# Layer 2's rows kept by a transfer instead of a ScalarE copy, one logarithm moved, and the order of three engines rewritten

## The chip, the cores and the metric

The kernel runs on 1 core of one Trainium2 chip. The metric is the device time of one execution in microseconds (us). The kernel before takes 1665.41 us, the median of 3 runs (1662.03 to 1665.67).

## What is computed

There are 16 independent samples ("batches" below), each with 512 rows of 256 features `x` and a 512x512 matrix `adj`. Two graph attention layers run one after the other, and their output goes through a gated attention that is biased by the logarithm of `adj`:

```python
# layer 1 (8 heads of 32), then layer 2 (1 head of 256)
def graph_attention(x, bias, W, a_src, a_dst):
    h = einsum('bnd,dhk->bhnk', x, W.reshape(D, H, Dh))
    s = einsum('bhnk,hk->bhn', h, a_src); t = einsum('bhnk,hk->bhn', h, a_dst)
    e = leaky_relu(s[:, :, :, None] + t[:, :, None, :], 0.2) + bias[:, None, :, :]
    return softmax(e) @ h                          # heads side by side
x2 = graph_attention(layer_norm(x,  g1, b1), adj, W1, ...) + x
x3 = graph_attention(layer_norm(x2, g2, b2), adj, W2, ...) + x2
# layer 3, 8 heads of 32
scores = Q @ K.T / sqrt(32) + (a[:, :, None] + c[:, None, :] + b_g) + log(adj + 1e-9)
out = softmax(scores) @ V + x3
```

## The kernel before

Rows lie on 128 partitions, so a 512-row matrix is four tiles. Everything is 32-bit; a transpose is a TensorE product with an identity matrix.

**Stages.** `first` prepares batches 0 and 1; `pair` is the body of a hardware loop of 14 rounds; `final` and `last` finish the last two batches. One round of `pair(n, a, b)` works on three batches at once: layer 3's attention of batch `b`, layer 2 and layer 3's projections of batch `a = b + 1`, and layer 1 of batch `n = b + 2`.

**Layer 3** is 32 units (8 heads times 4 row tiles). For unit `u`, TensorE forms scores (`score_of`, L1729) into one of the four banks of `ring_b`; VectorE adds the logarithm and finds the row's maximum (`biased`, L1284; four buffers `logits`); ScalarE takes exponentials (`exp_logits`, L785); TensorE transposes the four blocks (`turn_probs`, L1737) into another bank of `ring_b`; ScalarE copies them to `turned` (`keep_turned`, L798); and after every eight units TensorE multiplies with the values (`numerators`, L1755). `values_3` (TensorE L1609, VectorE L1270) makes the values, in two halves. `b_back` (L1664), VectorE's `normalised_rows` (L1221) and GpSimd's `attention_residual` (L635, which adds `x3_kept`) end the batch, and SyncE stores it.

**Layers 1 and 2** use the two banks of `ring_a`. Exponentials of `adj` are made by ScalarE (`exp_adjacency`, L683, after `adjacency_maxima` on VectorE, L1170), turned by TensorE (L1561) and copied by ScalarE (`exp_adjacency_turned`, L693). `layer_norm` (VectorE L1142) needs `x2` (batch `a`) or `x_rows` (batch `n`), which SyncE's queue loads. `target_maximum` (L1176) and `factor_rows` (ScalarE L702 to L708), `weights_1` and `weights_2` (VectorE L1215, L1254), and `a_group` (TensorE L1653) and `second_layer` (L1686) follow.

**Kept rows.** Layer 2's output `x3` is overwritten by the next batch while the residual at the end of layer 3 still needs it, so it is copied to `x3_kept`: by ScalarE in `keep_x3` (L738), the first thing in a round. It waits for `out_ready` (GpSimd has read the previous `x3_kept`) and for `rows2_emptied`. `x3_ready` releases the next `second_layer_rows` on VectorE and this round's residual on GpSimd.

**Tables.** ScalarE needs a table load (ACT_TABLE_LOAD) when it goes from exponentials to logarithms (`adjacency_logarithm`, L743, one for each half of `log_adj`) and back, and at the top of the loop.

**Order.** Every engine runs its instructions in the order in which `first`, `pair`, `final` and `last` call these helpers; nothing chooses at run time. The four lists `AF`, `A`, `BF`, `BL`, `Bb` ... (class `Banks`) say in which order banks are filled, and so which read must be over before a fill: a fill waits for the reader of the fill two (`ring_a`) or four (`ring_b`) places ahead of it.

Of the kernel before, what the change touches and what calls it, by code (L numbers as in the profile page):

```python
# [110 lines left out]
def two_gat_layers_then_biased_attention(  # L111
# [34 lines left out]
    with ExitStack() as ctx:  # L146
# [161 lines left out]
        def cols_fill(layer):  # L308
            return [(("cols", layer), "act")]
# [33 lines left out]
        def emptied(name):  # L343
# [9 lines left out]
            + of(0, cols_fill(0) + value_1_fills(0) + value_1_fills(1)) + of(0, g_fills(*range(0, 6)))  # L353
            + of(1, a_feature_fills(0)) + of(0, g_fills(6, 7)) + of(1, st_fill(0))
# [3 lines left out]
            + of(1, g_fills(2)) + of(0, value_2_fills(0) + value_2_fills(1) + g2_fill)  # L358
            + of(1, g_fills(*range(3, 8))),
# [3 lines left out]
            a_back_fills(0, 1) + a_back_fills(2, 3) + a_feature_fills(1) + st_fill(1) + cols_fill(1)  # L363
            + a_feature_fills(0) + g2_fill + value_2_fills(0) + value_2_fills(1) + st_fill(0) + cols_fill(0)
# [3 lines left out]
            a_back_fills(0, 1) + a_back_fills(2, 3) + a_feature_fills(1) + st_fill(1) + cols_fill(1) + g2_fill  # L368
            + value_2_fills(0) + value_2_fills(1),
# [5 lines left out]
            score_fills(*range(0, 4)) + turned_fills(0, 1) + score_fills(4) + value_3_fills(0) + score_fills(5)  # L375
            + turned_fills(2) + value_3_fills(1) + turned_fills(3) + score_fills(6) + turned_fills(4)
            + score_fills(7, 8) + turned_fills(5) + score_fills(9) + turned_fills(6, 7)
            + score_fills(*range(10, 13)) + turned_fills(*range(8, 11)) + score_fills(13) + turned_fills(11, 12)
            + score_fills(*range(14, 18)) + turned_fills(13) + feature_fills + score_fills(18)
            + turned_fills(14, 15) + q_fills + score_fills(19) + turned_fills(16) + score_fills(20) + gate_fill  # L380
            + turned_fills(17) + score_fills(21) + turned_fills(18) + score_fills(22) + turned_fills(19)
            + k_fills + turned_fills(20) + score_fills(23) + turned_fills(21) + score_fills(24, 25)
            + turned_fills(22) + score_fills(26) + turned_fills(23) + score_fills(27) + turned_fills(24, 25)
            + score_fills(28, 29) + turned_fills(26, 27) + score_fills(30, 31) + turned_fills(*range(28, 32))
            + back_fills,
            4, counted("b_filled"), emptied("b"))
        BF = Banks(
            score_fills(*range(0, 4)) + turned_fills(0) + score_fills(4) + turned_fills(1) + value_3_fills(0)
            + value_3_fills(1) + score_fills(5) + turned_fills(*range(2, 5)) + score_fills(*range(6, 10))
            + turned_fills(*range(5, 8)) + score_fills(10) + turned_fills(8) + score_fills(11, 12)  # L390
            + turned_fills(*range(9, 12)) + score_fills(*range(13, 16)) + turned_fills(*range(12, 15))
            + score_fills(16) + feature_fills + score_fills(17) + turned_fills(15) + score_fills(18, 19)
            + q_fills + turned_fills(16) + score_fills(20) + turned_fills(17) + score_fills(21) + gate_fill
            + turned_fills(18) + score_fills(22) + k_fills + score_fills(23) + turned_fills(19, 20)
            + score_fills(24, 25) + turned_fills(21) + score_fills(26) + turned_fills(*range(22, 25))
            + score_fills(*range(27, 30)) + turned_fills(25, 26) + score_fills(30) + turned_fills(27)
            + score_fills(31) + turned_fills(*range(28, 32)) + back_fills,
            4, counted("final_b_filled"), emptied("final_b"), used_once=True, follows=(Bb, Batch(B - 3)))
        BL = Banks(
            value_3_fills(0) + score_fills(*range(0, 4)) + value_3_fills(1) + turned_fills(0, 1)  # L400
            + score_fills(4, 5) + turned_fills(2) + score_fills(6) + turned_fills(3)
            + score_fills(*range(7, 10)) + turned_fills(*range(4, 7)) + score_fills(10) + turned_fills(7)
            + score_fills(11) + turned_fills(8, 9) + score_fills(12, 13) + turned_fills(10) + score_fills(14)
            + turned_fills(11) + score_fills(15) + turned_fills(12) + score_fills(16, 17)
            + turned_fills(*range(13, 16)) + score_fills(18, 19) + turned_fills(16) + score_fills(20)
            + turned_fills(17) + score_fills(21, 22) + turned_fills(18, 19) + score_fills(23) + turned_fills(20)
            + score_fills(24, 25) + turned_fills(21, 22) + score_fills(26) + turned_fills(23)
            + score_fills(27, 28) + turned_fills(24) + score_fills(29) + turned_fills(25, 26)
            + score_fills(30, 31) + turned_fills(*range(27, 32)) + back_fills,
            4, counted("last_filled"), emptied("last"), used_once=True, follows=(BF, Batch(B - 2)))  # L410

        def bank_a(ring, key):
            return ring_a[:, ring.bank(key), :]

# [1766 lines left out]
```

## Time and profile before

| what | us |
|---|---|
| median of 3 runs | 1665.41 |
| the profiled execution | 1665.8 |
| its span (first to last instruction) | 1664.0 |
| TensorE matmul busy | 1463.3 (88%) |
| ScalarE busy | 1185.0 (71%) |
| VectorE busy | 1063.2 (64%) |
| GpSimd busy | 217.9 (13%) |
| granted TensorE clock, mean | 0.958 |

The first 139 us are `first`, then come 14 rounds of `pair`, then `final` and `last`. The busy time of an engine says how much it has to do; what a change is worth is read from the waits, from who ended them, and from the clock in the stretch behind them.

### The profile page before, as it was taken

Reading aid. Unit: us, or ns where it says so; the run is one execution under the profiler, and the core shown is the slowest. Engines: PE = TensorE matmul, PEld = TensorE weight load, DVE = VectorE, ACT = ScalarE, POOL = GpSimd, SP = SyncE. Lnnn points to the kernel's source line nnn. Section 1 sums busy time; section 2 is a strip of 40 time slices with the busy share of each in tenths; the row PEclk is TensorE's granted clock in tenths of the full one; section 3 lists DMA queues with packets and bytes.
Section 4 is the critical chain, followed back from the end, with each engine's and each line's share of the span. In section 5 each row is a group of like instructions: output and inputs, shape, how many; then the busy total and the mean of one; then the engine's idle time right before and its main releaser. Section 6 shows DMA issues by size and latency. Waiting matters only on the chain.

```text
span 1664.0 us, 32748 instructions
## 1 busy us (share of the span) xinstructions
PE 1463.3 (88%) x9680; PEld 922.6 (55%) x9680; DVE 1063.2 (64%) x3190; ACT 1185.0 (71%) x2367; POOL 217.9 (13%) x192
## 2 busy tenths in 40 slices
PE   4787988989898997989989798998989989798977
PEld 2334646466464655656466464745657465565644
DVE  5855566766666686576676656676676667656434
ACT  2327677776776877677786767777687687867777
POOL 1002020111101011110111102011110101111100
PEclk8899999999999999999999999999999999999989
DMA  5004040221403123040322304022140312303030
GB/s 150 13 1 116 21 134 0 71 82 39 114 14 101 38 51 102 20 133 0 88 64 51 102 20 131 2 70 82 28 125 11 92 50 51 102 20 96 21 97 13
DMA packets 62163, 104.67 MB, mean 63 GB/s; under 512 B 14614, under 2 KB 32918, under 8 KB 62134
## 3 DMA queue, kind: packets, MB, share of 16 engines
q1 hardware_dynamic: 61030, 103.78, 23.7%
q10 hardware_dynamic: 1104, 0.53, 0.1%
q8 instruction: 15, 0.25, 0.1%
q14 instruction: 14, 0.11, 0.0%
HBM read 44.44 MB, written 8.39 MB: 32 GB/s over the span
## 4 chain that ended last, share of the span: by engine, by line
issue 71%; PE 11%; POOL 9%; ACT 5%; DVE 3%; POOLq 0%; DMA 0%; SPq 0%; ACTq 0%; DVEq 0%
POOL q_lo L604 2%; POOL x L626 2%; POOL rstd L597 2%; ACT logits L785 1%; DVE probs_a L1215 1%; PE ring_b L1737 1%; PE heads_a L1653 1%; PE ring_a L1609 1%; POOL k_lo L604 1%; ACT turned L798 1%; PE heads_b L1755 1%; POOL ac_parts L612 1%; PE ring_b L1707 1%; POOL qk_f L635 1%; PE heads_a L1686 1%
## 5 line engine op out<-in xcount | busy, mean ns | idle before, releaser
L785 ACT ACTIVATE logits<-logits,row_max 128x512 f32<-128x512 f32 x512 | 367.4, 721 | 78.3 <-DVE row_max L1284 77.0
L1284 DVE CUSTOM_DVE_ANT_0 logits<-ring_b,log_adj 128x512 f32<-128x512 f32 x512 | 341.7, 686 | 103.1 <-issue 50.1
L1737 PE MATMUL ring_b<-ident,logits 128*128 128x128 f32 x2048 | 308.3, 284 | 85.2 <-ACT logits L785 76.4
L798 ACT ACTIVATE turned<-ring_b 128x512 f32<-128x512 f32 x512 | 289.5, 593 | 94.7 <-PE ring_b L1737 93.9
L1737 PEld LDWEIGHTS ring_b<-ident,logits 128*128 128x128 f32 x2048 | 248.2, 145 | 163.8 <-issue 57.7
L1215 DVE SCALAR_TENSOR_TENSOR probs_a<-ring_a,fc_cols,exp_adj_t 128x512 f32<-128x512 f32 x480 | 327.8, 743 | 12.1 <-PE ring_a L1629 12.1
L1653 PE MATMUL heads_a<-probs_a,v 128*32 128x512 f32 x1024 | 257.3, 623 | 13.8 <-ACT heads L732 6.8
L1729 PE MATMUL ring_b<-k_stack,q_stack 100*128 100x512 f32 x512 | 231.4, 489 | 31.3 <-DVE v L1270 29.2
L1653 PE MATMUL heads_a<-probs_a,fc_cols 128*32 128x512 f32 x1024 | 257.2, 623 | 0.0
L1729 PEld LDWEIGHTS ring_b<-k_stack,q_stack 100*128 100x128 f32 x512 | 96.4, 196 | 86.7 <-DVE v L1270 42.0
L1653 PEld LDWEIGHTS heads_a<-probs_a,v 128*32 128x32 f32 x1024 | 54.1, 112 | 134.1 <-issue 85.2
L1755 PE MATMUL heads_b<-turned,v 128*32 128x256 f32 x2048 | 124.5, 384 | 2.1 <-ACT turned L798 2.1
L604 POOL TENSOR_TENSOR q_lo<-qk_f,q_hi 128x512 fp32r<-128x512 f32 x32 | 41.0, 1284 | 618.8 <-ACT q_hi L768 618.8
L1686 PE MATMUL heads_a<-v,probs_a 128*128 128x258 f32 x480 | 116.1, 384 | 0.0
L1755 PEld LDWEIGHTS heads_b<-turned,v 128*32 128x32 f32 x2048 | 64.4, 111 | 78.2 <-issue 42.6
L785 ACT ACTIVATION_READ_ACCUMULATOR logits<-logits,row_max 128x1 f32 x512 | 100.1, 196 | 0.0
L1262 DVE RECIPROCAL recip<-heads_a 128x1 f32<-128x1 f32 x60 | 10.1, 169 | 139.0 <-PE heads_a L1686 139.0
L1686 PEld LDWEIGHTS heads_a<-v,probs_a 128*128 128x128 f32 x480 | 88.4, 190 | 17.2 <-issue 6.2
L635 POOL TENSOR_TENSOR qk_f<-qk_f,x_kept 128x512 f32<-128x512 f32 x32 | 40.2, 1279 | 428.1 <-DVE qk_f L1221 428.1
L1221 DVE TENSOR_TENSOR qk_f<-ring_b,recip_b 128x512 f32<-128x512 f32 x32 | 20.7, 686 | 99.0 <-PE ring_b L1664 99.0
L1609 PE MATMUL ring_b<-wv,feat_b 128*128 128x256 f32 x256 | 72.9, 437 | 0.2
L732 ACT ACTIVATE heads<-heads_a 128x512 f32<-128x512 f32 x64 | 37.5, 587 | 37.8 <-PE heads_a L1653 37.7
(130 smaller groups left out, 2176.0 us busy)
## 6 DMA issues: line engine op xcount, KB each, us to landing
adj_rows<-in_adj_dram SPq DMA_DIRECT2D x16, 1024.0 KB, 6.3
log_adj<-in_adj_dram SPq DMA_DIRECT2D x32, 512.0 KB, 3.5
q_stack<-q_hi SPq DMA_DIRECT2D x128, 128.0 KB, 2.3
k_stack<-k_hi SPq DMA_DIRECT2D x128, 128.0 KB, 2.4
x_rows<-in_x_dram SPq DMA_DIRECT2D x16, 512.0 KB, 6.0
q_stack<-q_lo SPq DMA_DIRECT2D x64, 128.0 KB, 2.4
k_stack<-k_lo SPq DMA_DIRECT2D x64, 128.0 KB, 2.4
out_dram<-qk_f SPq DMA_DIRECT2D x16, 512.0 KB, 3.5
```

The costliest lines, as they stand in the source:

```text
L604: ins = pool.tensor_tensor(low[:, m, :], qk_f32[:, m, :], high[:, m, :].bitcast(F32), ALU.subtract)
L635: pool.tensor_tensor(out_rows[:, rows, :], out_rows[:, rows, :], x3_kept[:, rows, :], ALU.add).then_inc(out_ready, 1)
L785: nc.scalar.activation(tile, tile, ACT.Exp, bias=row_max[:, it, h:h + 1], scale=-1.0, accum_out=row_sum[:, it, h:h + 1]).then_inc(probs_b_ ...
L798: nc.scalar.activation(turned[:, n % TURNED, :, t * P:(t + 1) * P], bank_b(ring, ("turned", u)).rearrange("p (j i) -> p j i", i=P), ACT.Co ...
L1215: nc.vector.scalar_tensor_tensor(probs_a[:, (p + 1) % 2, k, jt, :], bank_a(ring, ("g", h)), fc_cols[:, 0, jt, 32 + h:33 + h], turned_exp[: ...
L1284: nc.vector.tensor_tensor_reduce(logits[:, u % LOG_BUFS, :], bank_b(ring, ("score", u)), log_adj[:, it, :], -1.0, FAR, ALU.add, ALU.min, r ...
L1609: mm = nc.tensor.matmul(as_rows(bank)[:, t, :], features[:, k, it * P:(it + 1) * P], w[:, k, :], start=(k == 0), stop=(k == KT - 1))
L1653: mm = nc.tensor.matmul(heads_a[c:c + DH, :], stationary, probs_a[:, (p + 1) % 2, k, jt, :], start=(jt == 0), stop=(jt == IT - 1), tile_po ...
L1686: mm = nc.tensor.matmul(heads[:, 0:D + 2], probs[:, jt, it * P:(it + 1) * P], v2[:, jt, :], start=(jt == 0), stop=(jt == IT - 1))
L1729: nc.tensor.matmul(bank_b(ring, ("score", u)), q_stack[0:STACK, h, it * P:(it + 1) * P], k_stack[0:STACK, h, :], start=True, stop=True).th ...
L1737: mm = nc.tensor.transpose(bank_b(ring, ("turned", u))[:, jt * P:(jt + 1) * P], logits[:, u % LOG_BUFS, jt * P:(jt + 1) * P], ident[:])
L1755: mm = nc.tensor.matmul(heads_b[32 * g:32 * g + 32, tiles[0] * P:(tiles[1] + 1) * P], v3[:, jt, h * DH:(h + 1) * DH], turned[:, (4 * hf + ...
```

## The change

Five things change. (1) `keep_x3` leaves ScalarE. It is a transfer on SyncE's queue, at the top of each round, ahead of the loads of `adj_rows` and `x_rows`; `x3_ready` now counts 16 for a transfer. (2) In `pair`, ScalarE takes the second half's logarithm behind `exp(0)` and the first half's behind the last `keep(31)`, where it stood ahead of `exp(31)`; `final` begins with the logarithm and ends with one. In `first` the logarithm stands behind `a_heads(n, 2)`. (3) ScalarE's, (4) VectorE's and (5) TensorE's calls are put in another order in all four stages, and the lists of fills with them. No other instruction is added or taken away but table loads. `exp_adjacency(n, a)` goes on ScalarE from behind `a_features(A, a, 1)` to behind `keep(9)`, with `adjacency_maxima(n, ...)` on VectorE taken apart and moved back accordingly. The core of the diff:

```diff
@@ SyncE @@
+            def keep_x3(b):
+                sp.wait_ge(out_ready, b.count(IT // 2))
+                sp.wait_ge(rows2_emptied, b.count(IT, IT))
+                sp.dma_start(x3_kept[:], x3[:]).then_inc(x3_ready, 16)
...
             def round_of(ring, n, a, b, into, following, source):
+                keep_x3(b)
                 if n is not None:
                     sp.wait_ge(exp_adj_ready, a.count(IT, IT))
                     load_adj(source)
...
@@ ScalarE @@
-            def keep_x3(b):
-                act.wait_ge(out_ready, b.count(IT // 2))
-                act.wait_ge(rows2_emptied, b.count(IT, IT))
-                nc.scalar.activation(x3_kept[:], x3[:], ACT.Copy).then_inc(x3_ready, 1)
...
@@ TensorE, pair @@
+                score(0)
                 a_back(A, a, (0, 1))
-                score(0)
                 score(1)
+                a_back(A, a, (2, 3))
                 score(2)
                 score(3)
-                a_back(A, a, (2, 3))
                 turn(0)
-                turn(1)
                 score(4)
                 values_3(Bb, b, 0)
+                turn(1)
+                turn(2)
                 score(5)
-                turn(2)
-                values_3(Bb, b, 1)
                 turn(3)
-                score(6)
                 a_features(A, a, a, 1)
                 turn(4)
+                score(6)
                 source_and_target(A, a, 1)
+                values_3(Bb, b, 1)
                 score(7)
...
@@ ScalarE, pair @@
                 factor_rows(A, a, n, 0)
+                keep(9)
+                exp_adjacency(n, a)
                 exp(11)
                 factor_columns(A, a, 0)
                 keep(10)
+                exp(12)
                 exp_adjacency_turned(A, a, n)
```

Where ScalarE's round begins, before (the first row is the copy's table load, L785 are exponentials, L743 the logarithm):

```order
L738 ACT_TABLE_LOAD
L738 ACTIVATE x3_kept<-x3 128x1024
L67 ISA
L785 ACTIVATE logits,row_sum<-logits,row_max 128x512
L67 REGISTER_ALU
L785 ACTIVATE logits,row_sum<-logits,row_max 128x512
L67 REGISTER_ALU
L785 ACTIVATE logits,row_sum<-logits,row_max 128x512
L742 ISA
L743 ACT_TABLE_LOAD
L743 ACTIVATE log_adj<-log_adj,eps 128x1024
```

and after, where L783 are the exponentials and L741 is the logarithm:

```order
L783 ACT_TABLE_LOAD
L783 ACTIVATE logits,row_sum<-logits,row_max 128x512
L740 ISA
L741 ACT_TABLE_LOAD
L741 ACTIVATE log_adj<-log_adj,eps 128x1024
L67 REGISTER_ALU
L783 ACT_TABLE_LOAD
L783 ACTIVATE logits,row_sum<-logits,row_max 128x512
```

The copy is gone, and one exponential instead of three stands ahead of the logarithm.

Where ScalarE's round ends, before (L732 and L804 copy heads, L798 keeps turned blocks):

```order
L743 ACT_TABLE_LOAD
L743 ACTIVATE log_adj<-log_adj,eps 128x1024
L731 REGISTER_ALU
L732 ACTIVATE heads_1<-heads_a 128x512
L63 REGISTER_ALU
L794 REGISTER_ALU
L798 ACTIVATE turned<-ring_b 128x4x128
L67 REGISTER_ALU
L785 ACT_TABLE_LOAD
L785 ACTIVATE logits,row_sum<-logits,row_max 128x512
```

and after (L796 keeps turned blocks, L802 copies the heads of layer 3):

```order
L796 ACTIVATE turned<-ring_b 128x4x128
L63 REGISTER_ALU
L796 ACTIVATE turned<-ring_b 128x4x128
L740 REGISTER_ALU
L741 ACT_TABLE_LOAD
L741 ACTIVATE log_adj<-log_adj,eps 128x1024
L801 REGISTER_ALU
L802 ACTIVATE feat_a<-heads_b 128x512
```

No exponential stands behind the logarithm any more, and the table load between them is gone.

VectorE behind the normalisation of `x2` (first row), before. L1170 are the maxima of `adj_rows`, BN_STATS is the layer norm that reads `x_rows`, L1270 the second half of the values:

```order
L1161 TENSOR_SCALAR heads_1<-x2,mean_var,rstd 128x256 x4
L1167 ISA
L1169 ISA
L1170 TENSOR_REDUCE neg_adj_max<-adj_rows 128x1 x4
L1142 BN_STATS stats<-x_rows 128x6 x4
...
L1150 TENSOR_SCALAR var_eps<-mean_var 128x4
L63 REGISTER_ALU
L1176 TENSOR_REDUCE t_max<-ring_a 1x1
...
L1270 TENSOR_TENSOR v3<-ring_b,bv 128x512
```

and after (L1279 is `biased`, L1265 the values):

```order
L1156 TENSOR_SCALAR heads_1<-x2,mean_var,rstd 128x256 x4
L1131 ISA
L1137 BN_STATS stats<-x_rows 128x6 x4
...
L1278 MEMSET waited 128x1
L1279 ISA logits,row_max<-ring_b,log_adj 128x512
...
L1156 TENSOR_SCALAR qk_f32<-x_rows,mean_var,rstd 128x256 x4
L1184 TENSOR_TENSOR g_hl<-fc_rows,g_hl 1x512
L63 REGISTER_ALU
L1265 TENSOR_TENSOR v3<-ring_b,bv 128x512
```

The maxima are gone from this place (they stand between units 7 and 12), so the instruction that reads `x_rows` comes right behind the normalisation, and unit 5 behind it.

## Rows read from the trace of the kernel before

**Rows 1.** Busy time by stretch: two rounds, then a dense part.

```profile
core 0: us, PE busy (x) PEld busy (x) DVE busy (x) ACT busy (x) POOL busy (x), PEclk, DMA share, GB/s
539.30:639.20 99.90, 91.18 (x605) 58.28 (x605) 65.65 (x199) 74.21 (x149) 13.51 (x12) 0.95 0.24 64
639.20:737.50 98.30, 88.30 (x605) 56.61 (x605) 65.66 (x199) 74.08 (x150) 13.50 (x12) 0.98 0.25 65
557.00:625.00 68.00, 66.96 (x456) 42.94 (x459) 46.45 (x127) 50.52 (x110) 6.44 (x5) 0.99 0.14 34
```

**Rows 2.** Waits in the 14 rounds: us in total, times, longest.

```profile
PE ring_b L1737 <- ACT logits L785: 67.9, 29, 3.5
...
ACT L738 <- POOL qk_f L635: 43.5, 13, 3.4
...
PE ring_b L1729 <- DVE v L1270: 29.2, 14, 4.6
```

**Rows 3.** Line 738: durations in ns (least, median, most), first and last start.

```profile
L738 ACT ACTIVATE x_kept<-x x15: 1042/1057/1061, 139.2 to 1528.3; 128x1024 f32<-128x1024 f32 x15
L738 ACT ACT_TABLE_LOAD  x14: 1283/1283/1283, 137.9 to 1429.1; - x14
```

**Rows 4.** Timeline, top of a round: start, us, engine, line, [idle before].

```profile
533.97 1.09 PE L1664 MATMUL ring_b<-ident,feat_a 128*128 128x128 f32 x8
...
534.66 1.29 DVE L1221 TENSOR_TENSOR qk_f<-ring_b,recip_b 128x512 f32<-128x512 f32 x2 [5.46 <-PE ring_b L1664]
...
535.43 2.51 POOL L635 TENSOR_TENSOR qk_f<-qk_f,x_kept 128x512 f32<-128x512 f32 x2 [24.65 <-DVE qk_f L1221]
...
538.04 1.28 ACT L738 ACT_TABLE_LOAD   x1 [3.34 <-POOL qk_f L635]
...
540.30 0.70 ACT L785 ACTIVATE logits<-logits,row_max 128x512 f32<-128x512 f32 x1
...
541.23 1.81 PE L1737 MATMUL ring_b<-ident,logits 128*128 128x128 f32 x8 [3.44 <-ACT logits L785]
...
543.82 1.15 ACT L743 ACTIVATE log_adj<-log_adj,eps 128x1024 f32<-128x1024 f32 x1
```

**Rows 5.** The page: exponentials and kept blocks; busy us, mean ns, idle before.

```profile
L785 ACT ACTIVATE logits<-logits,row_max 128x512 f32<-128x512 f32 x512 | 367.4, 721 | 78.3 <-DVE row_max L1284 77.0
...
L798 ACT ACTIVATE turned<-ring_b 128x512 f32<-128x512 f32 x512 | 289.5, 593 | 94.7 <-PE ring_b L1737 93.9
```

**Rows 6.** Timeline, later in that top: the x_rows load and the values wait.

```profile
540.71 0.37 SPq L488 DMA_DIRECT2D x_rows<-in_x_dram  x1
...
548.70 2.46 DVE L1170 TENSOR_REDUCE neg_adj_max<-adj_rows 128x1 f32<-128x512 f32 x4
...
555.05 0.86 PE L1729 MATMUL ring_b<-k_stack,q_stack 100*128 100x512 f32 x2 [1.89 <-DVE v L1270]
```

**Rows 7.** The page: x_rows loads, KB each, us from issue to landing.

```profile
x_rows<-in_x_dram SPq DMA_DIRECT2D x16, 512.0 KB, 6.0
```

**Rows 8.** Two stretches of transfers (columns of rows 1): stack moves alone, loads of adj_rows.

```profile
526.00:529.00 3.00, 1.12 (x9) 0.22 (x10) 0.80 (x2) 2.97 (x6) 0.00 (x0) 1.00 0.90 199
542.00:544.00 2.00, 2.00 (x7) 1.81 (x8) 0.82 (x6) 1.97 (x4) 1.02 (x1) 0.50 0.98 375
```

**Rows 9.** Timeline, middle: exponentials of adj turned, then copied.

```profile
578.12 1.04 PE L1561 MATMUL ring_a<-ident,probs_a 128*128 128x128 f32 x8
...
578.76 1.09 ACT L693 ACTIVATE exp_adj_t<-ring_a 128x512 f32<-128x512 f32 x2 [2.22 <-PE ring_a L1561]
```

**Rows 10.** Timeline, end of the round: second table load and what follows.

```profile
624.98 1.28 ACT L785 ACT_TABLE_LOAD   x1
...
627.22 1.11 PE L1737 MATMUL ring_b<-ident,logits 128*128 128x128 f32 x4 [1.55 <-ACT logits L785]
```

**Rows 11.** Timeline of ScalarE at the end of final and start of last.

```profile
1590.08 1.28 ACT L743 ACT_TABLE_LOAD   x1
...
1609.00 0.72 ACT L785 ACTIVATE logits<-logits,row_max 128x512 f32<-128x512 f32 x1 [6.16 <-DVE row_max L1284]
```

More of the change, by code:

```diff
@@ L1003, in final @@
-                exp(23)
-                exp(24)
+                keep(15)
+                exp(17)
+                exp(18)
+                keep(16)
+                exp(19)
+                b_features(BF, b)
+                keep(17)
+                keep(18)
+                keep(19)
+                exp(20)
+                exp(21)
+                exp(22)
+                q_or_k(BF, b, a, b, "q")
+                exp(23)
+                keep(20)
+                gate_rows(BF, b, a)
+                keep(21)
@@ L1018, in final @@
                 exp(31)
-                keep(28)
                 keep(29)
@@ L1052, in last @@
                 exp(10)
-                exp(11)
                 keep(8)
                 keep(9)
+                exp(11)
                 exp(12)
@@ L1956, in pair @@
                 score(28)
+                score(29)
                 group(1, 3)
                 numerators(Bb, b, 2)
-                score(29)
+                score(30)
+                turn(26)
+                score(31)
                 g(7)
-                turn(26)
                 turn(27)
-                score(30)
                 group(2, 0)
@@ L1967, in pair @@
                 group(2, 3)
-                score(31)
                 turn(28)
@@ L2012, in final @@
                 turn(7)
-                values_2(AL, a, (0,))
+                turn(8)
                 score(10)
-                turn(8)
                 values_2(AL, a, (1,))
+                score(11)
+                turn(9)
+                score(12)
                 numerators(BF, b, 0)
+                score(13)
                 second_layer(AL, a, (0,))
-                score(11)
-                score(12)
-                turn(9)
+                turn(10)
+                score(14)
+                turn(11)
@@ L2048, in final @@
-                queries_or_keys(BF, b, "k", wk)
-                score(23)
-                turn(19)
+                turn(17)
+                numerators(BF, b, 1)
+                score(20)
+                turn(18)
+                score(21)
+                turn(19)
+                score(22)
+                score(23)
+                queries_or_keys(BF, b, "q", wq)
                 turn(20)
                 score(24)
+                gates(BF, b)
+                turn(21)
+                turn(22)
@@ L2086, in last @@
                 score(3)
-                values_3(BL, b, 1)
+                score(4)
                 turn(0)
                 turn(1)
-                score(4)
                 score(5)
+                score(6)
                 turn(2)
-                score(6)
                 turn(3)
+                turn(4)
+                turn(5)
+                values_3(BL, b, 0)
+                values_3(BL, b, 1)
                 score(7)
@@ L2141, in last @@
                 turn(25)
+                score(30)
                 turn(26)
-                score(30)
                 score(31)
```

510 lines of the change are left out of this document (238 added, 272 removed).

## The prediction

> **What bounds the kernel now.** I read the busy time by stretch first. The copies of line 738 start at 139.2 and 1528.3 us with 14 rounds between them, so a round takes 1389.1 / 14 = 99.2 us [rows 3]. Two neighbouring rounds take 99.90 and 98.30, with TensorE busy for 91.18 and 88.30 and VectorE and ScalarE for 66 and 74 [rows 1]. TensorE is the engine to watch, idle for 8.7 and 10.0 us of a round. The granted clock is 0.95 and 0.98, where half speed (1.2 GHz) stands for 0.5 and full speed (2.4 GHz) for 1.0; a stretch at 1.2 GHz does half its work, so it costs (1 - 0.95) x 99.9 = 5.0 and (1 - 0.98) x 98.3 = 2.0 us. The work at full clock is then 91.18 - 5.0 = 86.2 and 88.30 - 2.0 = 86.3: the same. **A round is 86.2 us of TensorE work, about 9.4 of waits and 2.0 to 5.0 of low clock.** The change leaves the 86.2 alone.
>
> The waits, read second, say where the 9.4 lies. In the 14 rounds TensorE waits 67.9 us for exponentials before a transpose (L1737) and 29.2 for the values before a score (L1729), while ScalarE waits 43.5 us at line 738 for GpSimd [rows 2]. From 557 to 625 TensorE is busy for 66.96 of 68.00 us [rows 1]: no order can give anything there, it can only break it. So the timeline of the rest, third. At the top, `b_back` starts at 533.97, call it t = 0. GpSimd adds the residual from 535.43 for 2.51 us; only then ScalarE's table load (538.04) and the copy can run, and the first exponential starts at 540.30. TensorE waits 3.44 us for it, until 541.23 [rows 4]. At 555.05 it waits 1.89 us for VectorE's values [rows 6], and at 627.22 1.55 us for the exponential behind a table load of 1.28 [rows 10].
>
> **The change, part by part.**
>
> *The copy leaves ScalarE.* 16 copies of 1.06 us and, at line 738, 14 loads of 1.28 [rows 3], and above all the 3.34 us wait for GpSimd in front of them [rows 4]. The load stays, since an exponential now stands first, but it runs while ScalarE has nothing to do. VectorE's normalised rows end at 534.66 + 1.29 = 535.95 [rows 4], unit 0 follows at once (it is moved ahead of `first_layer_rows`), 0.7 later exp(0) can start: t = 2.7 instead of 6.3.
>
> *The logarithm behind exp(0).* 1.28 + 1.15 + 1.28 = 3.7 us (loads as in rows 3, the logarithm as at 543.82 in rows 4) now stand between exp(0) and exp(1), so exp(1) starts at 2.7 + 0.7 + 0.2 + 3.7 = 7.3, against 7.0 before (one exponential of 0.72 behind exp(0) [rows 5]). The gain of 3.6 us reaches exp(0) alone; but the load and logarithm that used to come at t = 8.6 (543.82 less 1.28) are then done, and from exp(3) on ScalarE is about 3 us ahead.
>
> *The logarithm behind keep(31).* One load less, and the exponential that ends the wait of 1.55 us [rows 10] has none before it. The load and the logarithm, 2.4 us, run beside the last products, where ScalarE waits for TensorE anyway. I take all 1.55 as gone, and with it the low clock behind it. Loads in all: five in each round, now four, so 14, and one more in the stages outside.
>
> The Trainium skill, page "ScalarE: Activation LUTs", section "What ACT_TABLE_LOAD costs", counts about 2.66 us for a switch, the load and a drain. Here the activation starts 1.3 us after the load does, so the trace does not show the drain. With the page's figure the 15 loads would be 40 us of ScalarE's time instead of 19, and the sum would still go by TensorE's waits.
>
> *The transfer.* It stands on SyncE's queue between the store and the load of `adj_rows`, and the load of `x_rows` comes behind both. It moves 512 KB. The trace has no such transfer. The nearest rows: the stack moves, memory to memory in the chip too, run at 199 GB/s, loads of `adj_rows` at 375 [rows 8]. That bounds it at 2.6 and 1.4 us; I take 2.6, as the stack moves are the same kind. By itself it is hidden: its readers come 30 us later or more. But `x_rows` is issued at t = 6.7 and lands 6.0 later, at 12.7 [rows 6, 7]; now at 12.7 + 2.6 = 15.3. VectorE used to need it at t = 17, behind the four maxima at 548.70 [rows 6]; with the maxima moved away it asks for it at t = 12, stands still for 3 us, and behind that instruction are queued unit 5, `target_maximum` and unit 6. For them wait TensorE's values (their bank is that of score 5), and ScalarE's factor rows.
>
> *The order.* I followed the three lists from t = 0 with durations of the trace, an exponential at 0.72 and a kept block at 0.59 or a little less behind one another [rows 5]. TensorE's waits in the new order come out as: 1.0 for the second `a_back` (VectorE now does unit 0 first); 2.4 in five small ones, for exp(2), exp(4) and banks; 3.0 for the second half of the values, because of `x_rows`; 1.4 around turn(6), for factor rows; and 1.4 in the transposes of the exponentials of `adj`. That last one is new: today ScalarE is idle there for 2.22 us and waits for TensorE [rows 9], afterwards `exp_adjacency` stands directly in front, and copies begin 2 us late for the two banks. Sum 9.2, against about 9.4 now. Behind this point TensorE runs without a wait to the end of the round in my working. So in plain waits the order gives little; it shifts them forward and makes the end dense. What it gives is the clock: with no wait between t = 45 and the end, no low stretch there. I take 2.0 us, the smaller of the two values that the rounds show, and keep 5.0 as the upper end. Then a round is 86.2 + 9.2 + 2.0 = 97.4, so 1.8 less, 14 x 1.8 = 25 us.
>
> *Outside the loop.* `final` has load, logarithm, load at 1590.08 in front of its last exponentials, 3.7 us on a path on which TensorE has little else: I count 3.0. In `last` ScalarE idles 6.16 us before its first exponential [rows 11]; the values no longer stand ahead of unit 0, of which I count 1.9. The copy leaves `last`, 1.1, and `final`'s top gains 1.0. Together 7. `first` is reordered by few places: 0, between -3 and +3.
>
> Sum: 25 + 7 = 32 from 1665.8, the profiled execution's time; the median is 0.4 below it. **Forecast 1633 us.**
>
> The transfer's price decides a third of the waits, so it is weighed once more. The rows give 199 GB/s for the stack moves. The Trainium skill, page "DMA: Bandwidth & Descriptors", section "Where 436 GB/s comes from", has the 435 GB/s of the fabric as the limit of such transfers; then it would be an estimated 1.2 us, the wait 1.4 shorter and the sum 1633 - 14 x 1.4 = 1613. The stack moves do not agree with it.
>
> **The rivals.**
>
> *The clock stays up (or the x_rows wait is small).* For it: the end of the round is dense. Against: a wait of 3 us remains at the top, and behind such a wait the clock is 0.50 now [rows 4, 8]. The clock's 2.0 us gone: 95.4, 3.8 x 14 = 53, and 7: 1605. The transfer at the rate of the loads (1.4 us in place of 2.6) gives 1.2 x 14 = 17 less than the forecast, 1616.
>
> *The top gives nothing.* Waits stay as worked out, but as many low stretches as now follow them, half of 2.0 + 5.0: 86.2 + 9.2 + 3.5 = 98.9, 0.3 x 14 = 4, and 7: 1655. For it: waits of the same size at the same place. Against: the one at the end is gone.
>
> *Slower: ScalarE is late for the turned adjacency.* the maxima of `adj_rows` are ready at 548.70 + 2.46 = 551.16, 27 us before TensorE turns their exponentials at 578.12 [rows 6, 9]; afterwards the exponentials end 0.5 us before, in my working, and `factor_rows`, `keep(9)` and the four exponentials are queued in one line in front of it. If ScalarE arrives 3 us later than worked out, TensorE waits 3 more and runs 1.7 at low clock: 102.1, 2.9 x 14 = 41 more, less 7: 1700. It decides from 2.3 us of lateness (99.7 a round, which the 7 us outside just pay). Against: ScalarE has 2.3 us less to do in a round.
>
> *The change does nothing of the sort, since another wait ended the top:* exp(0) then starts as late as now. Against it stands the row of 3.34 us, which names GpSimd. I give it no share of its own; it ends near 1655.
>
> **The numbers.** Forecast 0.50 (its own range 1620 to 1648), clock stays up or a quick transfer 0.18, the top gives nothing 0.20 (1648 to 1668), slower 0.12. A measurement of this kernel tells apart about 0.2%, 3.3 us. Faster: 0.50 + 0.18 + 0.13 = 0.81; within: 0.06; slower: 0.13. The range that leaves out about 2 in 10 reaches from the clock's rival at 1605 to the upper part of the third case: 1604 to 1660.
>
> **What would show it.** Right: exp(0) starts 2.7 us after `b_back`; no table load in front of exp(31); no TensorE wait from 45 us behind `b_back` to the next; VectorE waits 2 to 4 us for the transfer of `x_rows`; rounds of 97 to 98 us, with a clock of 0.98. Wrong: a wait of TensorE over 2 us for ScalarE's copies of the turned adjacency, the clock under 0.97 in the mean round, or VectorE not waiting for `x_rows` at all.

## The result and the profile after

The kernel after takes 1573.66 us (median of 4 runs, 1570.03 to 1575.73), against 1664.94 for the kernel before in the same session: a ratio of 0.945, 95% interval 0.944 to 0.947. That is 91 us faster. The forecast was 1633 with a range of 1604 to 1660, so the direction held, the size did not: a third of the gain was forecast, and the time lies 30 us below the low end.

The page after, its head and its clock line:

```profile
span 1568.2 us, 32776 instructions
PE 1423.6 (91%) x9680; PEld 891.6 (57%) x9680; DVE 1066.4 (68%) x3190; ACT 1158.0 (74%) x2336; POOL 218.2 (14%) x192
PEclk9999999999999999999999999999999999999999
```

ScalarE is busy 27 us less, VectorE and GpSimd about as long as before; TensorE is busy 40 us less, though it does the same products: the mean clock went from 0.958 to 0.989, so fewer of them are slow. Busy time by stretch, the view of [rows 1], of two neighbouring rounds and of the second half of the first (the columns are those of rows 1):

```profile
602.30:695.90 93.60, 88.45 (x610) 56.53 (x606) 65.93 (x198) 72.52 (x146) 13.48 (x11) 0.98 0.27 74
695.90:789.00 93.10, 87.43 (x610) 55.32 (x606) 65.94 (x198) 72.52 (x146) 13.49 (x11) 1.00 0.27 74
640.00:695.90 55.90, 54.89 (x412) 31.77 (x410) 37.78 (x99) 41.17 (x88) 6.42 (x5) 1.00 0.28 67
```

A round takes 93.1 to 93.6 us where it took 98.3 and 99.9, and its second half, 56 us long, holds 1.0 us in which TensorE does nothing. The waits of TensorE from the first `b_back` to the end of the loop (total us, times, longest), and VectorE's for `x_rows`, the view of [rows 2]:

```profile
PE ring_b L1604 <- DVE row_max L1279: 32.1, 26, 2.1
DVE stats L1137 <- DMA x_rows<-in_x_dram: 31.0, 13, 2.6
...
PE ring_a L1556 <- ACT exp_adj_t L697: 13.1, 13, 1.0
...
PE ring_a L1668 <- DVE x L1235: 11.3, 13, 0.9
...
PE ring_b L1732 <- ACT logits L783: 9.8, 24, 0.5
```

TensorE's waits for exponentials (L1737 before, L1732 now) fell from 65.0 us, in the same 13 rounds of the kernel before, to 9.8. The largest is now that of `values_3` (L1604), which the wait for `x_rows` on VectorE causes for the most part (`e8` below leaves 6.8 us of it). The top of a round, the view of [rows 4]:

```profile
602.26 1.09 PE L1659 MATMUL ring_b<-ident,feat_a 128*128 128x128 f32 x8
603.01 1.28 ACT L783 ACT_TABLE_LOAD   x1
604.89 0.72 ACT L783 ACTIVATE logits<-logits,row_max 128x512 f32<-128x512 f32 x1 [0.60 <-DVE row_max L1279]
605.56 1.09 PE L1668 MATMUL ring_a<-ident,heads 128*128 128x128 f32 x8 [0.87 <-DVE x L1235]
607.02 1.15 ACT L741 ACTIVATE log_adj<-log_adj,eps 128x1024 f32<-128x1024 f32 x1
607.54 0.55 SPq L534 DMA_DIRECT2D x_kept<-x  x1
608.38 0.38 SPq L488 DMA_DIRECT2D adj_rows<-in_adj_dram  x1
609.20 0.58 SPq L484 DMA_DIRECT2D x_rows<-in_x_dram  x1
616.14 1.41 DVE L1137 BATCH_NORM_STATS2 stats<-x_rows 128x6 f32<-128x256 f32 x4 [2.60 <-DMA x_rows<-in_x_dram]
619.01 2.80 PE L1604 MATMUL ring_b<-wv,feat_b 128*128 128x256 f32 x8 [2.11 <-DVE row_max L1279]
```

`exp(0)` starts 2.6 us after `b_back` where it took 6.3, and the wait of 3.44 us is gone. The transfer (L534) is issued 5.3 us after `b_back`, and VectorE stands 2.6 us for `x_rows`.

**Where the 91 us went.** Both profiled executions, cut at the starts of `b_back`. They are 95.7 us apart, as the profiled one of the kernel after is its fastest (1570.03):

| stretch | before | after | difference |
|---|---|---|---|
| up to the first `b_back` | 237.5 | 229.1 | -8.4 |
| 13 rounds | 1285.7 | 1212.3 | -73.4 |
| `final` | 79.6 | 71.4 | -8.2 |
| `last` | 53.6 | 47.9 | -5.7 |

A round became 5.65 us shorter: TensorE's idle time in it fell by 3.6 (9.29 to 5.68) and its busy time by 2.0, and of its time at 1.2 GHz, 6.6 us, 0.5 are left. That is not to say that the low clock cost 2.0. Slow products also fill time in which TensorE would have waited, so rounds of one kernel that differ in the clock can be equally long. Here is a round of the kernel before with 6.8 us at 1.2 GHz, as long as the one of 98.30 in [rows 1] that has 3.4:

```profile
732.10:830.40 98.30, 89.69 (x610) 57.83 (x606) 65.66 (x198) 74.07 (x148) 13.47 (x11) 0.97 0.24 65
```

and two rounds of `e11` (below), with none and with 3.4:

```profile
903.00:998.80 95.80, 87.94 (x609) 55.27 (x605) 65.56 (x198) 72.11 (x146) 13.48 (x11) 1.00 0.27 72
519.70:615.50 95.80, 89.29 (x610) 56.60 (x606) 65.57 (x198) 72.11 (x146) 13.47 (x11) 0.98 0.27 72
```

In the kernel after, the two rounds with one low stretch (at 1.2 GHz) are 0.2 to 0.4 us longer than the mean of the others. Only 5 of the 13 rounds of the kernel before are longer than 98.3: they take 99.9 us. They have a third low stretch, at the dense end of the round behind the wait of 1.55 us. That is 1.6 us in 5 of 13 rounds, 0.6 in the mean: the part of the 5.65 that these comparisons put down to the low clock. For the rest, the waits and the order are left.

### The profile page after: what moved, and what is told of

Same layout as the page of the kernel before. It is cut to its first block, busy times and chain, and to the rows that moved or that the text cites. A ratio compares the mean times of both kernels' runs of the same rounds, so it can differ in the third digit from the quotient of the medians.

```text
span 1568.2 us, 32776 instructions
## 1 busy us (share of the span) xinstructions
PE 1423.6 (91%) x9680; PEld 891.6 (57%) x9680; DVE 1066.4 (68%) x3190; ACT 1158.0 (74%) x2336; POOL 218.2 (14%) x192
## 4 chain that ended last, share of the span: by engine, by line
issue 70%; PE 11%; POOL 10%; ACT 4%; DVE 3%; DMA 1%; POOLq 1%; SPq 0%; ACTq 0%; DVEq 0%
POOL x L630 2%; POOL q_lo L608 2%; POOL rstd L601 2%; PE heads_a L1648 1%; ACT logits L783 1%; POOL qk_f L639 1%; PE ring_a L1604 1%; DVE probs_a L1210 1%; PE ring_b L1702 1%; PE ring_b L1732 1%; POOL k_lo L608 1%; POOL ac_parts L616 1%; ACT turned L796 1%; PE ring_a L1576 1%; PE heads_b L1750 1%
## 5 line engine op out<-in xcount | busy, mean ns | idle before, releaser
L783 ACT ACTIVATE logits<-logits,row_max 128x512 f32<-128x512 f32 x512 | 366.2, 719 | 69.6 <-DVE row_max L1279 67.2
L1279 DVE CUSTOM_DVE_ANT_0 logits<-ring_b,log_adj 128x512 f32<-128x512 f32 x512 | 344.2, 688 | 106.6 <-issue 75.3
L796 ACT ACTIVATE turned<-ring_b 128x512 f32<-128x512 f32 x512 | 289.7, 594 | 130.2 <-PE ring_b L1732 129.3
L1732 PE MATMUL ring_b<-ident,logits 128*128 128x128 f32 x2048 | 293.7, 276 | 16.2 <-ACT logits L783 11.3
L1732 PEld LDWEIGHTS ring_b<-ident,logits 128*128 128x128 f32 x2048 | 239.0, 141 | 93.5 <-issue 25.3
L1648 PE MATMUL heads_a<-probs_a,v 128*32 128x512 f32 x1024 | 247.1, 603 | 3.4 <-ACT heads L736 1.7
L1648 PE MATMUL heads_a<-probs_a,fc_cols 128*32 128x512 f32 x1024 | 247.0, 602 | 0.0
L1724 PEld LDWEIGHTS ring_b<-k_stack,q_stack 100*128 100x128 f32 x512 | 92.9, 191 | 46.0 <-issue 19.7
L1604 PE MATMUL ring_b<-wv,feat_b 128*128 128x256 f32 x256 | 66.5, 405 | 39.4 <-DVE row_max L1279 39.4
L783 ACT ACTIVATION_READ_ACCUMULATOR logits<-logits,row_max 128x1 f32 x512 | 99.7, 195 | 0.0
L1604 PEld LDWEIGHTS ring_b<-wv,feat_b 128*128 128x128 f32 x256 | 48.0, 196 | 61.8 <-DVE row_max L1279 56.1
```

Source lines behind the costliest of these rows:

```text
L783: nc.scalar.activation(tile, tile, ACT.Exp, bias=row_max[:, it, h:h + 1], scale=-1.0, accum_out=row_sum[:, it, h:h + 1]).then_inc(probs_b_ ...
L796: nc.scalar.activation(turned[:, n % TURNED, :, t * P:(t + 1) * P], bank_b(ring, ("turned", u)).rearrange("p (j i) -> p j i", i=P), ACT.Co ...
L1279: nc.vector.tensor_tensor_reduce(logits[:, u % LOG_BUFS, :], bank_b(ring, ("score", u)), log_adj[:, it, :], -1.0, FAR, ALU.add, ALU.min, r ...
L1604: mm = nc.tensor.matmul(as_rows(bank)[:, t, :], features[:, k, it * P:(it + 1) * P], w[:, k, :], start=(k == 0), stop=(k == KT - 1))
L1648: mm = nc.tensor.matmul(heads_a[c:c + DH, :], stationary, probs_a[:, (p + 1) % 2, k, jt, :], start=(jt == 0), stop=(jt == IT - 1), tile_po ...
L1724: nc.tensor.matmul(bank_b(ring, ("score", u)), q_stack[0:STACK, h, it * P:(it + 1) * P], k_stack[0:STACK, h, :], start=True, stop=True).th ...
```

## The experiments

All were run on the chip beside the kernel before. The table has, for each, the median, the ratio to before with its interval, and, from its trace, the mean of the 13 rounds between the first and the last `b_back` of the loop: length, TensorE's busy and idle time, and low, the time at 1.2 GHz. `e1` to `e4` and `e11` start from the kernel before, the others from the one after.

| kernel | median | ratio (95%) | round | busy | idle | low | `final` | `last` |
|---|---|---|---|---|---|---|---|---|
| before | 1664.9 | 1 | 98.90 | 89.61 | 9.29 | 6.6 | 79.6 | 53.6 |
| e1 transfer | 1644.8 | 0.988 (0.986-0.989) | 97.58 | 89.71 | 7.86 | 5.5 | 78.5 | 52.1 |
| e2 logarithm | 1627.8 | 0.978 (0.976-0.980) | 96.75 | 89.35 | 7.41 | 6.8 | 74.7 | 51.9 |
| e3 both | 1609.7 | 0.966 (0.965-0.968) | 95.58 | 88.65 | 6.92 | 3.4 | 76.3 | 50.3 |
| e4 e3, maxima moved | 1619.4 | 0.972 (0.971-0.974) | 96.25 | 89.03 | 7.22 | 3.2 | 76.4 | 50.0 |
| e11 e4, x_rows first | 1612.1 | 0.968 (0.966-0.969) | 95.92 | 88.90 | 7.03 | 2.6 | 76.5 | 49.9 |
| after | 1573.7 | 0.945 (0.944-0.947) | 93.26 | 87.58 | 5.68 | 0.5 | 71.4 | 47.9 |
| e5 copy back | 1605.5 | 0.964 (0.962-0.965) | 95.59 | 89.46 | 6.13 | 6.6 | 72.6 | 52.9 |
| e6 logarithm back | 1605.2 | 0.964 (0.963-0.966) | 95.53 | 87.93 | 7.59 | 0.5 | 73.0 | 47.9 |
| e7 transfer last | 1570.1 | 0.943 (0.941-0.945) | 92.92 | 87.42 | 5.51 | 0 | 72.9 | 47.9 |
| e8 x_rows first | 1541.2 | 0.926 (0.924-0.927) | 91.18 | 87.49 | 3.70 | 0 | 71.4 | 47.9 |
| e9 transfer, x_rows | 1545.4 | 0.928 (0.927-0.930) | 91.18 | 87.48 | 3.70 | 0 | 71.3 | 49.0 |
| e10 e8, turned first | 1532.8 | 0.921 (0.920-0.923) | 90.48 | 87.48 | 3.00 | 0 | 71.4 | 47.9 |

**One part at a time, on the kernel before.** The transfer alone, which puts the same `keep_x3` on SyncE as the kernel after:

```diff
@@ SyncE, round_of @@
+                keep_x3(b)
                 if n is not None:
@@ ScalarE: pair, final, last @@
-                keep_x3(b)
```

> The kernel before, with the copy of layer 2's rows as a transfer at the top of SyncE's round, and ScalarE's three calls of it gone; every other call stands where it stood. Theory A (the waits that the change removes add up, and the low clock goes with them): exp(0) starts 3 us earlier, TensorE's wait of 3.4 us at the top falls under 1, the rounds take 96 to 96.5 us, 1620 to 1630 us in all. Theory B (the parts give nothing without the new order, since VectorE is the next to be late at the top): the wait before the score of unit 7 grows from 1.9 to 4 us, the rounds take 98.5, 1652 to 1660 us.

The logarithm of the first half behind the last kept block alone:

```diff
@@ ScalarE, pair (final likewise) @@
-                adjacency_logarithm(a, 0)
                 a_heads(n, 2)
...
                 keep(31)
+                adjacency_logarithm(a, 0)
                 b_heads(b, 1)
```

> The kernel before, with the first half's logarithm moved behind keep(31) in the loop and in final. Nothing else. Theory A: the 1.55 us wait before the last transpose goes and the low clock behind it too, 1.6 to 3 us a round, with 3 us more in final: 1620 to 1640 us. Theory B: the logarithm ends later than the products, b_heads waits for it, and what is gained is given back: 1658 to 1668 us.

And both:

> The kernel before with both, the transfer and the logarithm behind keep(31). Theory A: the two gains add, within 10 us, so 1585 to 1610 us, with the clock above 0.98. Theory B: 1645 to 1660 us.

Measured: -20, -37 and -55 us; the two add up. `e1` lies between its two theories, `e2` and `e3` in the range of theory A, though the clock of `e3` is 0.972, not above 0.98. Their rows in the waits, first of the transfer alone, then of the logarithm alone:

```profile
PE ring_b L1736 <- ACT logits L787: 26.4, 23, 1.6
PE ring_b L1728 <- DVE v L1269: 22.7, 12, 1.9
PE ring_b L1728 <- ACT turned L800: 14.1, 12, 1.2
```

```profile
PE ring_b L1737 <- ACT logits L785: 43.1, 12, 3.6
PE ring_b L1729 <- DVE v L1270: 24.0, 12, 2.4
```

With the transfer the wait for exponentials loses its 3.4 us at the top and keeps that of 1.6 at the end, and a new one of 1.2 for kept blocks (L1728) takes back part: the front of the round is tight behind it. With the logarithm moved it is the reverse, 12 waits of 3.6 at the top and none at the end. So each edit removes exactly the wait that the prediction named for it. With both, 36 of the 91 us are left. They belong to the rest of the change: the second half's logarithm behind `exp(0)`, and the order of the three engines with the lists of fills.

**What of the order?** The maxima of `adj_rows` and `exp_adjacency` moved in the old order, with everything else as in `e3`:

```diff
@@ against e3, VectorE and ScalarE @@
-                adjacency_maxima(n, 0)
-                adjacency_maxima(n, 1)
-                adjacency_maxima(n, 2)
-                adjacency_maxima(n, 3)
                 layer_norm(n, 0)
...
+                adjacency_maxima(n, 0)
                 unit(8)
+                adjacency_maxima(n, 1)
                 unit(9)
...
-                exp_adjacency(n, a)
                 keep(4)
...
                 keep(9)
+                exp_adjacency(n, a)
```

> As e3, and exp_adjacency(n, a) on ScalarE behind keep(9) with the four adjacency maxima on VectorE at units 8 to 12 as in the changed kernel; TensorE's order and the fills are those of before. Theory A: the wait of 1.9 us before the score of unit 7 goes as well, but VectorE now waits for x_rows as in the changed kernel: 1575 to 1595 us, near the changed kernel's 1574. Theory B (TensorE's new order is what pays): not below 1620 us.

Measured: 10 us slower than `e3`, at the edge of theory B. Waits of `e4`:

```profile
DVE stats L1141 <- DMA x_rows<-in_x_dram: 38.4, 12, 4.5
PE ring_b L1728 <- ACT turned L800: 27.2, 25, 1.4
PE ring_b L1728 <- DVE v L1269: 26.9, 12, 3.3
```

Moved away, the maxima no longer cover the time of the load, and VectorE stands 3.2 us a round (38.4 / 12). The queue is also fuller than in the kernel after: `x_rows` lands 8.0 us after its issue here, 8.2 in `e3` and 7.5 in `e2`, which has no transfer. In all three the load of `log_adj` for the logarithm at the end of the round falls right ahead of the store (in `e3` at 618.69, the store at 619.81), in the kernel after 5.2 us ahead of it. To see whether that hides a gain, `e11` loads `x_rows` first (the edit of `e8` below):

> The kernel e4 (old order of TensorE; transfer, logarithm behind keep(31), adjacency maxima and exponentials late) with x_rows loaded first and the transfer last. Theory A: VectorE's 3.2 us wait for x_rows goes, TensorE's 2.2 us wait before the score of unit 7 with it, and the low clock behind: 1580 to 1595 us. What then lies above the same queue order in the changed kernel (1541 us) is TensorE's order. Theory B: the waits for kept blocks in front of scores hold it at 1605 to 1620 us.

It takes 7 of the 10 us back and is still no better than `e3`, as theory B had it. So the moved maxima are worth nothing by themselves. What is left between `e11` and `e8` (below), which have the same order of the queue, is worth 71 us: TensorE's new order and the fills, the other moves on ScalarE and VectorE, and the second half's logarithm behind `exp(0)`. Which of these does it was not taken apart.

**One part undone, in the kernel after.** The copy back on ScalarE, first in the round (no transfer):

```diff
@@ against after: SyncE, then ScalarE in pair, final and last @@
-                keep_x3(b)
                 if n is not None:
...
+                keep_x3(b)
                 exp(0)
```

> The changed kernel with the copy on ScalarE again, first in each round, no transfer. Theory A (waits and low clock add up in any order): exp(0) starts 3.6 us later, the logarithm is behind it, and TensorE waits 3 to 4 us more in front of turn(0), minus the 2 us that VectorE no longer waits for x_rows; the low clock comes back at the top. Rounds of 95.5 to 97, 1605 to 1625 us. Theory B (the new order has slack for it): under 1585 us.

Measured: +32 us, as theory A had it. A round is 2.33 us longer, but TensorE idles only 0.45 more in it; it is busy for 1.9 more, with 6.6 us at 1.2 GHz instead of 0.5. Timeline of TensorE, and two stretches of the same round (columns of rows 1):

```profile
711.68 1.09 PE L1669 MATMUL ring_a<-ident,heads 128*128 128x128 f32 x8 [0.87 <-DVE x L1236]
...
715.78 0.65 PE L1733 MATMUL ring_b<-ident,logits 128*128 128x128 f32 x4 [2.54 <-ACT logits L781]
```

```profile
708.40:717.00 8.60, 5.19 (x40) 4.28 (x37) 7.66 (x32) 5.08 (x7) 5.03 (x4) 1.00 0.62 166
717.00:724.00 7.00, 6.07 (x22) 4.46 (x21) 4.44 (x17) 6.88 (x13) 1.02 (x1) 0.51 0.47 171
```

The same two stretches of the kernel after:

```profile
695.90:704.50 8.60, 7.09 (x49) 5.68 (x45) 7.66 (x32) 7.80 (x11) 5.03 (x4) 1.00 0.60 192
704.50:711.50 7.00, 5.51 (x28) 2.97 (x26) 4.59 (x18) 4.92 (x11) 1.02 (x1) 1.00 0.58 214
```

With the copy, waits of 0.87 and 2.54 us stand close together at the top, TensorE does 5.19 us of work in 8.6, and the next 7 us run at 0.51, in 12 of the 13 rounds. In the kernel after it does 7.09, and the clock stays at 1.00. Idle time barely grows for two reasons. The wait at the top takes the place of the one for the values: with no transfer in the queue and everything 2 us later, VectorE hardly waits for `x_rows` (1.4 us in all). And the low clock turns waits into work. In the first of the 13 rounds it falls 3.6 us later than in the others, behind the first half of the values (L1605); this is that round, then the next:

```profile
237.69 0.65 PE L1733 MATMUL ring_b<-ident,logits 128*128 128x128 f32 x4 [2.54 <-ACT logits L781]
...
238.41 1.89 PE L1605 MATMUL ring_b<-wv,feat_b 128*128 128x256 f32 x8
242.28 0.78 PE L1733 MATMUL ring_b<-ident,logits 128*128 128x128 f32 x4 [1.97 <-ACT logits L781]
```

```profile
333.38 0.65 PE L1733 MATMUL ring_b<-ident,logits 128*128 128x128 f32 x4 [2.54 <-ACT logits L781]
...
334.10 2.91 PE L1605 MATMUL ring_b<-wv,feat_b 128*128 128x256 f32 x8
337.96 2.29 PE L1733 MATMUL ring_b<-ident,logits 128*128 128x128 f32 x8 [0.95 <-ACT logits L781]
```

The values take 1.0 us more, the wait behind them is 1.0 shorter, and the next transposes start 4.6 us behind the first ones in both; the rounds take 95.7 and 95.6 us. So the 2.33 us are not simply the clock. Starts of TensorE's work behind `b_back`, in the rounds shown above:

| | after | e5 | later by |
|---|---|---|---|
| turn(0) | 4.7 | 7.4 | 2.7 |
| turn(1) | 8.2 | 12.0 | 3.8 |
| the transposes of `a_features` | 10.6 | 15.4 | 4.8 |
| second half of the values | 16.4 | 19.0 | 2.6 |

ScalarE's lateness gives 3.8, the slow products between turn(1) and `a_features` add 1.0, and where the kernel after waits for `x_rows` more than 2 are taken back. How much shorter the round would be with the copy and a full clock, no run shows.

The logarithm back ahead of `exp(31)`:

```diff
@@ against after: ScalarE, pair (final likewise) @@
                 exp(30)
+                adjacency_logarithm(a, 0)
                 exp(31)
...
                 keep(31)
-                adjacency_logarithm(a, 0)
                 b_heads(b, 1)
```

> The changed kernel with the first half's logarithm ahead of exp(31) again in the loop and in final, so that a table load stands behind it. Theory A: a wait of 1 to 2 us in front of the last transposes and low clock behind it, rounds of 95 to 96, 1595 to 1615 us. Theory B (exp(31) stands early enough in the new order to hide 3.7 us): 1574 to 1580 us, with the clock unchanged at 0.99.

Measured: +31.5 us, the time of theory A without its low clock: nearly all of it is plain waits. The row that is new:

```profile
PE ring_b L1732 <- ACT turned L796: 23.1, 12, 1.9
```

1.9 us in each round, and idle time grows by 1.91 (5.68 to 7.59). No low clock follows it, where behind the wait of 1.55 us at the same end of the kernel before the clock fell in 5 of 13 rounds. The size of one wait does not tell what the clock does.

**The wait for x_rows.** The queue's order after is transfer, `adj_rows` (1 MB), `x_rows` (512 KB). Is it the transfer that makes `x_rows` late, or `adj_rows`? First the transfer behind both loads; the condition `out_ready` stands in the store ahead of it already, so the transfer's own is left out:

```diff
@@ against after: SyncE, round_of @@
-                keep_x3(b)
                 if n is not None:
                     sp.wait_ge(exp_adj_ready, a.count(IT, IT))
                     load_adj(source)
                     load_x(a, source)
+                keep_x3(b)
```

> The changed kernel with the transfer of x3 issued behind the loads of adj_rows and x_rows instead of ahead of them (its wait for out_ready is dropped, since the store of the round before has waited for the same count). Theory A (the transfer's 2.6 us of queue time delay x_rows, VectorE waits for it, and TensorE for VectorE): VectorE's wait for x_rows falls from 2.8 to under 0.5 us, TensorE's wait before the second half of the values by 1.5 to 2, 1548 to 1558 us. Theory B (something else is late at the same time): 1568 to 1575 us.

Then `x_rows` ahead of `adj_rows` too (`load_x`, the wait, `load_adj`, `keep_x3`):

> As the run before, and the load of x_rows ahead of the load of adj_rows too. VectorE needs adj_rows only behind unit 7. Theory A: x_rows lands 2 us before VectorE asks; equal to the run before or up to 5 us faster, 1545 to 1558 us. Theory B: adj_rows waits for x2_ready and for 1 MB of other transfers, the maxima are late: 1560 us and more.

And with the transfer first again (`keep_x3`, `load_x`, the wait, `load_adj`):

> The changed kernel with SyncE's queue in the order transfer of x3, load of x_rows, load of adj_rows. It tells apart what made x_rows late. Theory C (the 1 MB of adj_rows ahead of it): as with both moved, 1541 to 1548 us, VectorE not waiting for x_rows. Theory A (the 0.5 MB of the transfer ahead of it): 1560 us or more, with VectorE waiting 1.5 us or more.

Time from issue to landing (the last number), of `e8` and then of `e9`:

```profile
adj_rows<-in_adj_dram SPq DMA_DIRECT2D x16, 1024.0 KB, 7.0
x_rows<-in_x_dram SPq DMA_DIRECT2D x16, 512.0 KB, 3.5
x_kept<-x SPq DMA_DIRECT2D x16, 512.0 KB, 7.7
```

```profile
adj_rows<-in_adj_dram SPq DMA_DIRECT2D x16, 1024.0 KB, 6.4
x_rows<-in_x_dram SPq DMA_DIRECT2D x16, 512.0 KB, 3.7
x_kept<-x SPq DMA_DIRECT2D x16, 512.0 KB, 3.2
```

| queue's order | x_rows lands after | median |
|---|---|---|
| before: adj, x_rows | 6.0 | 1664.9 |
| after: transfer, adj, x_rows | 6.7 | 1573.7 |
| e7: adj, x_rows, transfer | 6.4 | 1570.1 |
| e8: x_rows, adj, transfer | 3.5 | 1541.2 |
| e9: transfer, x_rows, adj | 3.7 | 1545.4 |

`e7` is theory B, `e9` theory C, and `e8` is 4 us faster than the low end of its theory A. The transfer costs `x_rows` 0.2 to 1.1 us (6.4 to 6.7 and 3.5 to 3.7 here, 7.5 to 8.2 from `e2` to `e3`, 6.0 to 6.8 in `e1`, 5.6 to 6.7 from `e5` to the kernel after); the load of `adj_rows` ahead of it costs about 3. Behind the latter VectorE waits (27.0 us in 13 rounds in `e7`, none in `e8` and `e9`), and of TensorE's wait for the values 6.8 us of 32.1 are left. That is worth 1.7 to 2.1 us a round and 28 to 29 us in all (`e7` to `e8`, and the kernel after to `e9`), from swapping two loads. The section "Queues, rings and completion order" of the Trainium skill's page "DMA: Bandwidth & Descriptors" says that each DMA engine consumes a queue's descriptors in their order; by that, the trace agrees: what is issued in front of `x_rows` is what delays it, and what is behind it delays it little.

**One wait more.** In `e8` TensorE's largest wait is the one that the prediction named as new, 1.0 us in each round for the copies of the turned exponentials. ScalarE does `exp(12)` right in front of them, and that result is not urgent:

```diff
@@ against e8: ScalarE, pair @@
                 keep(10)
-                exp(12)
                 exp_adjacency_turned(A, a, n)
+                exp(12)
```

> The fastest version so far (x_rows, adj_rows, then the transfer) with ScalarE's copies of the turned adjacency ahead of exp(12) instead of behind it. TensorE waits 1.0 us a round for those copies. Theory A: 0.7 of it goes, 10 us: 1529 to 1534 us. Theory B: exp(12) is late for turn(12) and the wait only moves: 1538 to 1545 us.

The wait, in `e8` and in `e10`:

```profile
PE ring_a L1555 <- ACT exp_adj_t L696: 13.1, 13, 1.0
```

```profile
PE ring_a L1555 <- ACT exp_adj_t L696: 4.0, 13, 0.3
```

Measured: 1532.82 us, ratio 0.921, 41 us faster than the kernel after and the fastest here: theory A. The wait gives 0.7 us a round, 8 in all.

## Why the prediction was right and wrong

The two waits that the change removes were named rightly. The size was not right, and the step that failed is "So in plain waits the order gives little": the waits of the new round were worked out as 9.2 us, against 9.4 before, and are 5.7. The forecast of a round was 86.2 + 9.2 + 2.0 = 97.4, and 7 outside; measured was 87.4 + 5.7 + 0.2 = 93.3, and 14 in `final` and `last` alone. Over 14 rounds the waits carry 49 us of the miss of 60, the low clock 25 and the stages outside 10; the work of a round, taken too small, takes back 17, and the round before, 98.9 and not 99.2, another 4.

- **exp(0) at 2.7 us.** Right: 2.6. The wait that named GpSimd in [rows 4] was the real bound, and behind it stood only VectorE's row maximum, as worked out.
- **The wait of 1.55 us at the end of the round gone.** Right, and `e2` and `e6` show from both sides that the logarithm there makes a wait. TensorE runs almost without a wait through the second half, as worked out.
- **Waits of 9.2 in the new order.** Wrong, the largest miss: 5.7. With the two moves alone and the old order (`e3`) idle time is already 6.9; the working took away the waits of 3.44 and 1.55 and put as much back. By rows of after, each divided by 13: second `a_back` 0.9 (worked out 1.0), exponentials and the first half of the values 1.3 (2.4), second half of the values 1.9 (3.0), factor rows 0.5 (1.4), turned `adj` 1.0 (1.4). Each but the first was taken too long. Why the small ones were too long stays open: the work of TensorE between them was taken too short (next point), by which it would arrive too early everywhere, but 1.2 us in a round can be a part of it only.
- **Work of 86.2.** Mis-sized. It took each stretch at 1.2 GHz for half lost. In `e7` to `e10`, with no low stretch at all, TensorE is busy for 87.4 us a round: that is the work. For the kernel before that leaves 89.6 - 87.4 = 2.2 of busy time for 6.6 us at 1.2 GHz, a third and not a half. In length it is less: the two rounds of [rows 1] differ by 6.8 us at 1.2 GHz and by 1.6 us, where the prediction's prices, 5.0 and 2.0, differ by 3.0. The idle times beside them, 8.7 and 10.0, showed it: the round with more low clock waits less.
- **The low clock stays at 2.0.** Wrong: 0.2. The step said that a wait of 3 us remains at the top and that the clock falls behind such a wait. The wait shrank to 1.9 to 2.1, and the short ones in front of it no longer lie close together. The rival "the clock stays up", 1605, had the clock right and lacked the shorter waits; that its 2.0 us would all be gained in length is not shown.
- **The transfer's price, 2.6 on the landing of x_rows.** Mis-sized: 0.7 (6.0 to 6.7), at most 1.1 in any pair, below both bounds that were taken, the rate of the stack moves and that of the loads. The Trainium skill's figure for the fabric, page "DMA: Bandwidth & Descriptors", section "Where 436 GB/s comes from", gave an estimated 1.2, which is nearer. The step added the time of its bytes at one rate to the landing behind it, as if nothing of the two ran side by side. VectorE's wait of 2.6 us in the range of 2 to 4 is in part luck: `x_rows` landed at 13.9 and not 15.3 us behind `b_back`, and VectorE asked at 11.3 and not 12. Without the transfer ahead of it (`e7`) 2.1 us of the wait stay (27.0 / 13). It comes from the maxima that had moved away and the load of `adj_rows` in front; the first stood in the working, and `e4` shows it.
- **Outside the loop 7.** Too small: `final` and `last` gave 8.2 and 5.7. In `last` ScalarE's first exponential waits 1.5 us where it waited 6.2 [rows 11]:

```profile
1509.85 1.28 ACT L741 ACT_TABLE_LOAD   x1
1511.14 1.15 ACT L741 ACTIVATE log_adj<-log_adj,eps 128x1024 f32<-128x1024 f32 x1
...
1515.56 0.72 ACT L783 ACTIVATE logits<-logits,row_max 128x512 f32<-128x512 f32 x1 [1.49 <-DVE row_max L1279]
```

- **`first` at 0.** 8.4 us went up to the first `b_back`, which holds `first` and most of a round of the loop; a round's gain is 5.65, so `first` gave 3 or so, at the edge of its bounds.
- **Slower: ScalarE late for the turned adjacency.** Fell. The wait is 1.0 us, and no lateness of 2.3 appeared. But it was the right place to look: `e10` takes 0.7 of it.
- **Table loads.** In the rows above the load ends at 1509.85 + 1.28 = 1511.13 and the logarithm starts at 1511.14: again no drain behind a load, as the prediction read it.

Open stays which of the moves make up the 36 us of the order, and what exactly decides the clock in `e5` against `e6`.

## What to carry over

When a copy is moved to a queue, list what the queue loads behind it and when each is asked for, and put the load that is needed first at the front: two loads swapped gave here 28 us, about as much as the copy (20 in `e1`, 32 in `e5`). Before a stretch at low clock is charged to a round, compare rounds of the same kernel that differ in the clock: where a wait stands behind the stretch, as at the top here, the slow work costs little or no length, and where none does it costs about half of the stretch. And when an order is worked out, compare its waits with what the single moves remove from the old order; a sum that puts all of it back needs a reason for each term.

## What was not expected of the hardware

- **The clock does not follow the idle time of a round.** `e5` idles 6.13 us and has 6.6 us at 1.2 GHz; after idles 5.68 and has 0.5; `e6` idles 7.59 and has 0.5. The largest single waits are 2.5, 2.1 and 2.0 us. What differs is where they stand.
- **A low stretch costs what no wait behind it takes back.** Rounds of the kernel before with 3.4 and with 6.8 us at 1.2 GHz both take 98.3 us, the two rounds of `e11` shown, with none and with 3.4, both 95.8. At the dense end of the kernel before, one more such stretch costs 1.6 us, about half of its time.
- **A transfer inside the chip of 512 KB lands in 3.2 to 3.5 us** when it stands right behind the store (`e9`, after), and in 7.7 behind 1.5 MB of loads (`e8`). A load of 512 KB takes 3.5 to 3.7 in front of the load of 1 MB and 5.6 to 6.7 behind it (7.5 to 8.2 in `e2` to `e4`), while the load of 1 MB itself goes only from 6.1 to 6.4 in front to 6.4 to 7.0 behind it (`e9`, `e8`).
